# Flags folded to four blocks, and four small moves, in a four-layer graph network on one core

### Which function is being tuned?

```python
# every layer: h = relu(layernorm(x)); x = x + layer(h, adj)
# layer 0: mean over neighbours
deg = adj.sum(axis=1, keepdims=True) + 1.0
z = concatenate([h, adj @ (h @ neigh_W.T) / deg]) @ lin_W.T
# layer 1: keep the TOP = 700 largest of each row; a row with fewer positive entries keeps all
filt = tanh(adj * adj) * (adj > 0)
feat = relu(top_k_of_rows(filt, 700) @ (tanh(h @ W_proj + b_proj) @ W_gcn) + b_gcn)
# layer 2: 32 experts, weighted by node
node = h @ W1
x2 = einsum('nk,nkf->nf', node, einsum('nc,kcf->nkf', h, W2))
z = relu(adj @ x2 + node @ b)
# layer 3: three rounds; A = adj scaled by dinv on both sides
n = layernorm(relu(A @ hw) + residual) * g + be
```

### What does the change do?

The count's 13 blocks of flags are added up by VectorE in two steps (13 to 7, 7 to 4), and TensorE sums 4 blocks. The folds stand at the end of VectorE's step, behind the subtraction of the turned row; the first two tiles' counts come later in the tile. In the opening, loads of x wait for the weights and for each other, and the adjacency for the last of them; the two weight splits change places; TensorE turns the tile after next ahead of the product from the third tile on, not from the second; the first split of the adjacency is made at the last tile but one. The first expert pair has buffers of its own, in the ring of the adjacency's halves, and the second of each two pairs has its parts elsewhere; layer 2's first low block is written inside the last group of experts. The last tile's sum isn't multiplied by dinv: its residual is divided by dinv instead, and the small constant of the norm is scaled by the degree.

```diff
+FOLDS = (7, 4)
...
+        EHI, ELO = ([at(f"E{part}{s}", [P, C, 2 * F], F32R, (hn_at if s else hi_at + 16 * F * C) + 8 * F * C * i)
+                     for s in range(2)] for i, part in enumerate(("HI", "LO")))
+        EFIRST = at("EFIRST", [P, C, 2 * F], F32, ring_at)
+        EHIF, ELOF = (at(f"E{part}F", [P, C, 2 * F], F32R, ring_at + 8 * F * C * (1 + i)) for i, part in enumerate(("HI", "LO")))
...
+            sp.wait_ge(w0_in, 32)
             sp.dma_start(X[:, FIRST:AHEAD, 0:F], xs[:, FIRST:AHEAD, :]).then_inc(x_in[FIRST], 16)
             sp.dma_start(X[:, AHEAD:2 * AHEAD, 0:F], xs[:, AHEAD:2 * AHEAD, :]).then_inc(x_in[AHEAD], 16)
-            sp.wait_ge(x_in[1], 16)
+            sp.wait_ge(x_in[AHEAD], 16)
             sp.dma_start(X[:, 2 * AHEAD:T, 0:F], xs[:, 2 * AHEAD:T, :]).then_inc(x_in[2 * AHEAD], 16)
-            sp.wait_ge(x_in[AHEAD], 16)
+            sp.wait_ge(x_in[2 * AHEAD], 16)
             load(LAYER0, Tile(0, 0), adjb)
...
-            sp.wait_ge(lo_ready, RAW_PRIME + 2 * T * LAYER2 - 1)
-            sp.wait_ge(hi_used, PRIME + 2 * T * LAYER2 - 1)
-            sp.dma_start(EW[:, 0, :, :], e_w2[0]).then_inc(ew_in[0], 16)
+            sp.wait_ge(lo_ready, RAW_PRIME + 2 * (T * LAYER2 - 1))
+            sp.dma_start(EFIRST[:, :, :], e_w2[0]).then_inc(ew_in[0], 16)
...
+                if isinstance(k.t, int) and k.t == T - 2:
+                    hi(LAYER0, first, 0)
...
-            tiles(act, step0, TAIL, 2, lambda: hi(LAYER0, first, 0))
+            tiles(act, step0, TAIL, 2)
...
+            def folded(p, k):
+
+                if p == LAYER0:
+                    wide = HB
+                    for i, kept in enumerate(FOLDS):
+                        dve.wait_ge(nz_added, len(FOLDS) * k.t + i + 1)
+                        upper, lower = NZ[:, 1, kept * P:wide * P], NZ[:, 1, 0:(wide - kept) * P]
+                        done = nz_added if kept != FOLDS[-1] else nz_ready
+                        nc.vector.tensor_tensor(lower, lower, upper, ALU.add).then_inc(done, 1)
+                        wide = kept
...
+                    elif one_region(p, k):
+                        dve.wait_ge(last_scaled, 2)
+                        nc.vector.scalar_tensor_tensor(out=Y[:, :], in0=main_of(k.s), scalar=0.0, in1=RLAST[:, :],
+                                                       op0=ALU.max, op1=ALU.add).then_inc(y_ready, 1)
...
+                            if end and t == FIRST_LOW:
+                                dve.wait_ge(ein_done, done_before)
+                                lo(LAYER2, first, 0)
...
                     if old:
                         turned(p, k.prev())
+                    if new:
+                        folded(p, k.next())
...
-                    for j in range(HB):
+                    for j in range(FOLDS[-1]):
                         mm = nc.tensor.matmul(pcnt[k.s][:, 0:2], NZ[:, 1, j * P:(j + 1) * P], ONEB[:, :],
-                                              start=j == 0, stop=j == HB - 1)
+                                              start=j == 0, stop=j == FOLDS[-1] - 1)
...
             def step0(k):
-                if beyond(k.t) and k.before(T - 2):
+                early = isinstance(k.t, int) and k.t < 2
+                if not early and k.before(T - 2):
                     turn0(k.next().next())
...
-                if not beyond(k.t):
+                if early:
                     turn0(k.next().next())
...
                     part(p, k, 0, False, {5: over_sum} if into_layer1 else {})
                     part(p, k, 0, True)
-                    if p == LAYER0 and not beyond(k.t - 1):
-                        count(p, k)
...
                     part(p, k, 1, False)
+                    if p == LAYER0 and not beyond(k.t - 1):
+                        count(p, k)
```

More of the change, by code:

```diff
@@ L72, with tiles @@
 LAST = Tile(T // 2 - 1, 1)
-def tiles(eng, step, tail=2, pairs=1, before_tail=None):
+def tiles(eng, step, tail=2, pairs=1):
     step(Tile(0, 0))
@@ L83, in tiles @@
             step(Tile(pairs * v + 1 + i, 1, odd))
-    if before_tail:
-        before_tail()
     for t in range(T - tail, T):
@@ L132, in build @@
         EW = at("EW", [P, 2, C, 2 * F], F32, hi_at)
-        EHI, ELO = ([at(f"E{part}{s}", [P, C, 2 * F], F32R, hi_at + 8 * F * C * (2 + 2 * s + i)) for s in range(2)]
-                    for i, part in enumerate(("HI", "LO")))
+        EHI, ELO = ([at(f"E{part}{s}", [P, C, 2 * F], F32R, (hn_at if s else hi_at + 16 * F * C) + 8 * F * C * i)
+                     for s in range(2)] for i, part in enumerate(("HI", "LO")))
+        EFIRST = at("EFIRST", [P, C, 2 * F], F32, ring_at)
+        EHIF, ELOF = (at(f"E{part}F", [P, C, 2 * F], F32R, ring_at + 8 * F * C * (1 + i)) for i, part in enumerate(("HI", "LO")))
+        HN_ROWS = -(-16 * F * C // (4 * FP))
         FROW = at("FROW", [P, NP], F32, h_at)
@@ L210, in build @@
         EPSC = sb("EPSC", [P, 1])
+        EPSDEG = sb("EPSDEG", [P, 1])
+        RLAST = at("RLAST", [P, F], F32, cross_at)
         IDLE = sb("IDLE", [P, 2])
@@ L251, in build @@
         hi_ready, lo_ready, hi_used, lo_used = sem("hi_ready"), sem("lo_ready"), sem("hi_used"), sem("lo_used")
-        nz_ready, nz_used = sem("nz_ready"), sem("nz_used")
+        nz_ready, nz_added, nz_used = sem("nz_ready"), sem("nz_added"), sem("nz_used")
         sq_ready, th_ready = sem("sq_ready"), sem("th_ready")
@@ L281, in build @@
         out_ready, out_done, x_shifted = sem("out_ready"), sem("out_done"), sem("x_shifted")
+        last_scaled = sem("last_scaled")
         x_out, xl_in = [sem("x_out0"), sem("x_out1")], [sem("xl_in0"), sem("xl_in1")]
@@ L337, in build @@
         FIRST_CUTS = 5
+        FIRST_LOW = 4
         PAIRS = T // 2 - 1
@@ L494, in _ @@
             sp.wait_ge(node_ready, T)
+            sp.wait_ge(ein_done, EIN_PRIME + T)
             for p in (LAYER2, LAYER3A, LAYER3B):
@@ L562, in norm @@
                         nc.gpsimd.tensor_tensor(DINV[:, :], DEG[:, :], HALF[:, :], ALU.pow).then_inc(dinv_done, 1)
+                        nc.gpsimd.tensor_tensor(RDEG[:, :], DEG[:, T - 1:T], PLUS[:, :], ALU.pow).then_inc(dinv_done, 1)
                     pool.wait_ge(ve_done, n + 1)
@@ L782, in _ @@
             turned0(first)
+            act.wait_ge(wx_in, 16)
+            nc.scalar.activation(WHI[:, :, F:2 * F], W[:, :, F:2 * F], ACT.Copy).then_inc(wx_hi, 1)
             act.wait_ge(wc_done, 2)
             nc.scalar.activation(WHI[:, 1, 0:F], pwc[1][:, 0:F], ACT.Copy).then_inc(w_hi, 1)
-            act.wait_ge(wx_in, 16)
-            nc.scalar.activation(WHI[:, :, F:2 * F], W[:, :, F:2 * F], ACT.Copy).then_inc(wx_hi, 1)
             row0(first.next())
             row0(first.next().next())
-            tiles(act, step0, TAIL, 2, lambda: hi(LAYER0, first, 0))
+            tiles(act, step0, TAIL, 2)
             keep0(LAST)
@@ L825, in into_layer2 @@
                     prev = LAST.prev()
+                    act.wait_ge(ew_in[0], 16)
+                    nc.scalar.activation(EHIF[:, :, :], EFIRST[:, :, :], ACT.Copy).then_inc(ehi_ready, 1)
                     row(LAYER1, prev)
@@ L828, in into_layer2 @@
                     turned(LAYER1, prev)
-                    act.wait_ge(hi_used, PRIME + 2 * T * LAYER2)
-                    act.wait_ge(lo_ready, RAW_PRIME + 2 * T * LAYER2)
-                    cut_e(0, 0)
                     dense_1(LAYER1, prev)
@@ L840, in into_layer2 @@
                     params(LAYER2)
-                    act.wait_ge(lo_used, PRIME + 2 * T * LAYER2)
+                    act.wait_ge(split_lo, T + HN_ROWS)
                     cut_e(0, 1)
@@ L973, in positive @@
                     nc.vector.scalar_tensor_tensor(out=NZ[:, 1, :], in0=raw_of(p, k, 1), scalar=0.0, in1=NZ[:, 0, :],
-                                                   op0=ALU.is_gt, op1=ALU.add).then_inc(nz_ready, 1)
+                                                   op0=ALU.is_gt, op1=ALU.add).then_inc(nz_added, 1)
+            def folded(p, k):
[7 more added lines that the diff above has]
+                        wide = kept
             def squared(p, k, q):
@@ L1019, in sums @@
                         dve.wait_ge(out_ready, T - 1)
-                        total = main_of(k.s)
                     else:
@@ L1024, in sums @@
                         dve.wait_ge(sum_ready, n + 1)
-                        total = SUM[:, :]
                     if p == LAYER2:
@@ L1028, in sums @@
                                                        op0=ALU.max, op1=ALU.add).then_inc(y_ready, 1)
+                    elif one_region(p, k):
+                        dve.wait_ge(last_scaled, 2)
+                        nc.vector.scalar_tensor_tensor(out=Y[:, :], in0=main_of(k.s), scalar=0.0, in1=RLAST[:, :],
+                                                       op0=ALU.max, op1=ALU.add).then_inc(y_ready, 1)
                     else:
-                        nc.vector.tensor_scalar(SUM2[:, :], total, 0.0, column(DINV, t), ALU.max,
```

(24 more changed lines are left out.)

### Where does the old version spend its time?

The page is one execution under the profiler, slowest core; times in us unless marked ns, Lnnn a source line. Parts: engine busy times, 40 slices in busy tenths (PEclk is TensorE's granted clock), DMA queues, the critical chain, the costliest instruction groups (busy, mean ns, idle before and its releaser), DMA issues.

```text
span 2228.4 us, 42741 instructions
## 1 busy us (share of the span) xinstructions
PE 2213.6 (99%) x13761; PEld 1963.3 (88%) x13761; DVE 1692.2 (76%) x3373; ACT 879.8 (39%) x1147; POOL 305.2 (14%) x357
## 2 busy tenths in 40 slices
PE   9999999999999999999999999999999999999999
PEld 6999998999988888888888888888888888888888
DVE  7878878999886666666667676777777777777777
ACT  6444447777720000000013444444444444443332
POOL 5000003555500000000000000000000000002222
PEclk9999999999999999999999999999999999999999
DMA  4544443555310000000102555454545555556664
GB/s 143 179 153 152 145 149 127 172 175 174 125 42 19 20 10 19 10 19 10 71 0 95 182 167 192 168 190 161 182 157 191 164 176 168 168 179 221 218 212 138
DMA packets 66172, 292.28 MB, mean 131 GB/s; under 512 B 7344, under 2 KB 24112, under 8 KB 66096
## 3 DMA queue, kind: packets, MB, share of 16 engines
q1 hardware_dynamic: 55952, 282.12, 37.6%
q10 hardware_dynamic: 10144, 9.31, 1.3%
HBM read 284.59 MB, written 6.82 MB: 131 GB/s over the span
## 4 chain that ended last, share of the span: by engine, by line
PE 96%; DVE 2%; issue 1%; DMA 1%; ACT 1%; POOL 0%; SPq 0%; DVEq 0%; ACTq 0%; POOLq 0%
PE bank L1475 31%; PE bank L1510 28%; PE bank L1521 21%; PE bank L1506 7%; PE bank L1507 7%; PE bank L1561 1%; DMA X<-in_x 1%; DVE LO L989 0%; PE bank L1536 0%; DVE RAW L981 0%; PE bank L1590 0%; DVE H L1132 0%; PE bank L1629 0%; ACT H L703 0%; DVE RAWX L981 0%
## 5 line engine op out<-in xcount | busy, mean ns | idle before, releaser
L1475 PE MATMUL bank<-EHI,H 128*128 128x512 f32 x1664 | 521.3, 394 | 0.5 <-DVE ELO L1313 0.5
L1323 DVE SCALAR_TENSOR_TENSOR ACC<-bank,NODE,ACC 128x256 f32<-128x256 f32 x806 | 353.3, 479 | 176.8 <-PE bank L1475 163.6
L1475 PEld LDWEIGHTS bank<-EHI,H 128*128 128x128 f32 x1664 | 312.7, 188 | 74.2 <-DVE ACC L1323 1.2
L574 POOL TENSOR_TENSOR RSTD<-VE,HALF 128x1 f32 (+1 forms) x130 | 130.9, 1007 | 1775.7 <-DVE VE L1043 1775.7
L1521 PE MATMUL bank<-H,LO 128*128 128x256 f32 (+1 forms) x2704 | 358.8, 283 | 0.4 <-DVE LO L989 0.4
L1521 PEld LDWEIGHTS bank<-H,LO 128*128 128x128 f32 x2704 | 338.6, 189 | 5.5 <-DVE LO L989 1.1
L1510 PE MATMUL bank<-H,HI 128*128 128x512 f32 x1352 | 333.7, 396 | 0.0
L610 ACT ACTIVATE HI<-RAW 128x1664 fp32r<-128x1664 f32 x156 | 248.4, 1593 | 210.7 <-PE bank L1510 132.5
L1475 PE MATMUL bank<-ELO,H 128*128 128x512 f32 x832 | 327.3, 393 | 0.0
L1506 PE MATMUL bank<-H,HI 128*128 128x258 f32 (+1 forms) x1326 | 325.1, 286 | 0.0
L1510 PE MATMUL bank<-LOW_HIGH,HI 128*128 128x512 f32 x1326 | 324.8, 394 | 0.0
(11 more groups left out here) (184 smaller groups left out, 2548.6 us busy)
## 6 DMA issues: line engine op xcount, KB each, us to landing
RAW<-in_adjb SPq DMA_DIRECT2D x156, 832.0 KB, 4.4
RAWX<-in_adjb SPq DMA_DIRECT2D x52, 832.0 KB, 4.4
RAWY<-in_adjb SPq DMA_DIRECT2D x52, 832.0 KB, 4.7
RAWZ<-in_adjb SPq DMA_DIRECT2D x52, 832.0 KB, 4.5
EW<-in_e_w SPq DMA_DIRECT2D x16, 512.0 KB, 3.5
adj_top<-X ACTq DMA_DIRECT2D x26, 128.0 KB, 4.5
XL<-adj_top SPq DMA_DIRECT2D x26, 128.0 KB, 4.1
out<-XL ACTq DMA_DIRECT2D x26, 128.0 KB, 2.4
```

Source lines behind the costliest of these rows:

```text
L574: nc.gpsimd.tensor_tensor(column(RSTD, k.t), column(VE, k.t), HALF[:, 0:1], ALU.pow).then_inc(rstd_done, 1)
L1323: nc.vector.scalar_tensor_tensor(out=ACC[:, t, :], in0=source, scalar=column(NODE[:, t, :], 2 * i + k), in1=ACC[:, t, :], op0=ALU.mult, op ...
L1475: mm = nc.tensor.matmul(psum, lhs(l, a), rhs(r, a), start=a == 0 and i == 0, stop=a == C - 1 and i == 2)
```

### How long did it take before?

| | |
|---|---|
| profiled execution | 2230.22 us, span 2228.4 us |
| TensorE matmuls busy | 2213.6 us, 99% of the span |
| VectorE busy | 1692.2 us, 76% |
| ScalarE busy | 879.8 us, 39% |
| share of TensorE in the chain that ended last | 96% |
| granted TensorE clock | 1.00 |
| multiplication of the last tile's sum (line 1030, VectorE) | starts at 2222.92 us, 0.48 us |

### What was expected?

TensorE, busy 99% of the span, was taken as the bound; gains of 1.0 (count less folds), 1.5 (opening), 0.5, 0.4 and 0.5 us sum to 3.9, so 2227.4 us, 8 times in 10 between 2222.5 and 2231.8 us.

### Faster or slower?

The kernel needs nearly the same time, 0.46% more.

The changed kernel takes 2241.08 us (median of 5 runs, 2239.76 to 2242.05), the kernel before 2230.32 us in runs beside it: 1.0046 times the time, 95% interval 1.0031 to 1.0060. It is 10.8 us slower.

A forecast was written before the change was run, and what follows sets the result against it.

The forecast's parts named there:

- The reordered loads I take as neutral, since the same bytes must land before the loop goes on: Opening: the new order of the loads was to cost or gain nothing.
- The opening's other moves: Opening: moving the split behind the loop and the early transposes takes about 1.5 of 2.5 us of waits on ScalarE's rows.
- The price of the folds: VectorE, first layer: two bf16 folds a tile take 0.55 and 0.35 us, at twice the fp32 pace.
- The balance of count and fold in the later tiles: First layer: 6.1 us saved on counts over 26 tiles, 5.2 us lost to waits, about 1 us stays.
- the folds' wait: First layer: TensorE waits about 0.4 us for the folds, on 13 odd tiles alone, 5.2 us in all.
- The sum: Whole kernel: gains of 1.0 + 1.5 + 0.5 + 0.4 + 0.5 = 3.9 us, giving 2227.4 us.
- The small gains: First expert's low part 0.5 us, low block of the layer behind the experts 0.4, multiplication at the end 0.5.
- The rival named: First layer: folds at fp32 pace lose 7 us, 3 gained elsewhere; 2236 us if late loads cost 1; slower: 0.09.

### Why was the prediction wrong?

The prediction was 2227.4 us, a gain of about 4 us; the kernel became 10.8 us slower. The main cause is twofold and was isolated. The new order of the opening's loads costs 4.3 us up to layer 0's first product (it starts at 58.61 us against 54.36 us with the old order, and the whole kernel takes 2235.4 instead of 2241.1 us). The folds on VectorE cost 2.9 us in layer 0's first tiles, and by moving VectorE's code they cost about 2 us in the experts (without the folds the kernel takes 2234.2 us; between the profiled executions 1.5 us of that difference is a stretch of TensorE at half clock, not the folds). With both undone it takes 2230.1 us, the time before.

- **"The reordered loads I take as neutral, since the same bytes must land before the loop goes on": this step failed.** The bytes are the same, but with a wait between two loads the second was asked for only when the first had landed. The last 14 tiles of x were asked for at 11.82 us, not 6.45, and landed at 19.67, not 16.37; from 10 to 14 us the DMA engines moved 71 GB/s, with the old order 358. The opening loop can't go on without these tiles: TensorE stood still for 4.7 us (1.3 before), and then ran 3.4 us at half clock. The opening's other moves, put at 1.5 us, gained 0.5 us with the old load order, and 1.1 us with the folds out as well; that term was right in its direction and too large.
- **The price of the folds was right.** Predicted 0.55 and 0.35 us, measured 549 and 358 ns: 0.5 ns for each further element, where the fp32 additions took 1.05. That bf16 would run at twice the pace was the author's choice between two values, which no row of the kernel before showed; the changed kernel's trace does, with 0.5 ns against 1.05.
- **The balance of count and fold in the later tiles was right.** Predicted: 0.235 us saved a tile, 0.4 us waited on every second tile, about 1 us left. Measured: 0.23 saved, 0.41 waited, 0.6 us gained between the fifth tile and the last.
- **The first tiles were missed: here the folds' wait was mis-sized.** The sum took the boundary of one tile at 212 us for all 26. At the layer's start VectorE has a backlog (busy 40.7 of 43 us from 57 to 100 us, 43.9 of 50 from 200 to 250), so there the folds, 0.9 us a tile, came out as TensorE's waits: 3.4 us lost up to the fifth tile, 0.5 us without the folds.
- **The experts were missed, as a place where nothing changes.** No sum or product there got longer. But VectorE's loop had moved within its program: behind each jump back VectorE stood still for 2.5 to 2.6 us, as before the change (2.5 to 2.8), and after three sums for another 0.95 to 1.06 us, which is new. At 771.94 and 774.33 us packets of 8192 bytes of instructions start, and VectorE goes on 2.1 and 2.0 us behind them. With the first pause alone TensorE doesn't wait (kernel before, 690 to 1120 us); with both it waits at each of the five jumps, 1.1 us in all, and a pass of the loop takes 72.8 instead of 72.3 us. 14 writes to an unused tile ahead of the loop, which only shift the code, brought 2.5 of 2.8 us back.
- **The small gains were right.** The first expert pair gained about 0.7 us (0.5 predicted; read where no half-clock stretch hides it), layer 2's first low block 0.6 (0.4), the last tile 0.5 (0.5). In the time they hardly show: with the loads and the folds undone the kernel takes the time before, since 0.5 us in the first tiles and 0.7 us in the experts, and a half-clock stretch in part of the executions, stand against them.
- **The rival named was the wrong one.** Folds at fp32's pace were to cost 7 us, and late loads 1 us beside them; the folds took 0.5 ns for each further element, 0.9 us together, the loads cost 4.3 us, and the rest of the loss came from two stages that the prediction didn't look at.

About 1.5 us more separate the two profiled executions between layers 0 and 1, where that of the changed kernel has 6.8 us at half clock and that of the kernel before none, after the same work of TensorE. No run shows it to be an effect of the change: the kernel before too has a lower mean clock (0.998) in 15 of 29 executions, and takes 1.2 us longer in them. What decides it stays open. So do the rest of 0.8 us in the experts without the folds, and 0.6 us that the changed kernel loses slowly in layer 3.

### What carries over to other kernels?

Before loads are put in sequence, look at the rate while they run side by side: where the DMA engines are already kept busy (here at 342 to 405 GB/s), a wait between loads leaves them a gap (71 and 137 GB/s here), and what hangs on the last load pays. Work moved to an engine that is idle on average must be priced where that engine is behind, at the start of a stage (here VectorE was busy for 40.7 of 43 us), not at a boundary in its middle. After any change of an engine's program, compare the stages that it didn't touch: here 14 instructions put ahead of a loop brought back 2.5 us in it. And before a difference of a microsecond is put down to a change, see whether the granted clock of the same kernel varies from one execution to the next (here 0.998 in 15 of 29, which took 1.2 us longer on average).

### What did the runs show of the hardware that wasn't expected?

A loop on VectorE of 370 instructions a pass went with 28 instruction packets of 8192 bytes in 430 us and a pause of about 2.6 us behind the jump in the changed kernel; with 14 more writes ahead of it, which shift its start, it went with 3 packets and a pause of 0.23 us. The pause cost TensorE nothing that shows while it stood alone (before the change); with a second one of about 1 us behind it, a pass took 0.5 us longer. That shift alone took away 25 of the packets and both pauses. Why this place spares them and the others don't wasn't tested.

TensorE's granted clock had stretches at 0.50 of full speed at two places above all (and one of 3.4 us at 83.6 us of the kernel with 14 more writes). One, of 3.4 us from about 22 us on, stood in each of the three kernels with late loads, behind 4.4 to 4.9 us in which TensorE waited. The other, between layers 0 and 1, came behind 3 us in which products started 0.3 us apart, with a single wait of 0.2 us, and in three of the six traces only, for 3.4 us with the loads as before and for 6.8 us in the other two; in the changed kernel the granted clock from 366 to 374 us is 0.57. The three kernels with the old load order have none in the opening, where TensorE's longest wait from 5 to 26 us is 1.3 or 1.4 us. What sets the clock was not tested.
